# Gated attention: three score banks for the first pass, one for the second, and value products in halves

### What is the reference?

```python
attn = jax.nn.softmax(jnp.einsum('bhnd,bhmd->bhnm', q, k) * scale, axis=-1)
...
gw = jax.nn.softmax(jnp.einsum('bhnd,hmd->bhnm', q, gp) / t, axis=-1)
group_weight = jnp.einsum('bhnm,bhkm->bhnk', gw, gw)
attn = attn * group_weight
attn = attn / (attn.sum(axis=2, keepdims=True) + 1e-08)
out = jnp.einsum('bhnm,bhmd->bhnd', attn, v)
```

### What was edited?

The first pass gets three PSUM banks for its scores and the second pass one (before: two and two). TensorE serves `keys` of a chunk first, then `score` of the chunk after it, then the gate's product of the chunk before. The value products of a tile, 8 in one place before, are made in two halves: the first at the end of the next tile, the second in the second chunk of the tile after that; so w, vs and their sums become rings of three. The loops over heads and over pairs of tiles are unrolled on every engine.

```diff
-    SCORE_A, SCORE_B, GATE, O_BANK = range(0, 2), range(2, 4), range(4, 6), 6
-    NA = len(SCORE_A)
+    SCORE_A, SCORE_B, GATE, O_BANK = range(0, 3), range(3, 4), range(4, 6), 6
+    NA, NB, WB = len(SCORE_A), len(SCORE_B), 3
...
-        w = ph.sb("w", [128, 2, L])
-        vs = ph.sb("vs", [128, 2, dh])
+        w = ph.sb("w", [128, WB, L])
+        vs = ph.sb("vs", [128, WB, dh])
...
-        def bank(first, k, c):
-
-            return ps[:, first[(NC * k + c) % len(first)], 0:chunks[c][1]]
+        def bank(first, t, c):
+
+            return ps[:, first[(NC * t + c) % len(first)], 0:chunks[c][1]]
...
-                    pair(h, 4, two, QT - AHEAD + 4, False)
+                    run(h, 4, two, QT - AHEAD + 4, 2, False)
                 if two:
                     flush(two)
                 if h or one:
                     if one:
                         attend(one)
-                    pair(h, AHEAD, one, 0, True)
-                    with eng.Fori(1, (QT - AHEAD) // 2) as i:
-                        pair(h, AHEAD + 2 * i, one, 2 * i, False)
+                    run(h, AHEAD, one, 0, QT - AHEAD, True)
                 end(h, one, two)
-            def head(n, i=0):
-                return Head(n + 3 * i, n % 3, i + n // 3)
+            def head(n):
+                return Head(n, n % 3, n // 3)
             step(head(0), None, None)
             step(head(1), head(0), None)
-            rounds, left = (nhb - 2) // 3, (nhb - 2) % 3
-            with eng.Fori(0, rounds) as i:
-                for u in range(2, 5):
-                    step(head(u, i), head(u - 1, i), head(u - 2, i))
-            for u in range(nhb - left, nhb):
-                step(head(u), head(u - 1), head(u - 2))
+            for n in range(2, nhb):
+                step(head(n), head(n - 1), head(n - 2))
...
-                rounds = (nhb - 3) // 3
-                with sp.Fori(0, rounds) as i:
-                    for u in range(3):
-                        step(Head(3 * i + u + 1, (u + 1) % 3, None), Head(3 * i + u, u, None), True)
-                for n in range(3 * rounds, nhb - 1):
+                for n in range(nhb - 1):
...
+                def score(h, t, c):
                     pe.wait_ge(s_exped, CHUNKS * h.n + NC * t + (c + 1))
                     for n, (q, k, rows) in enumerate(score_sets):
-                        last = product(bank(SCORE_A, k_, c), q, k, rows, h.buf, t, c, n == 0, n == len(score_sets) - 1)
+                        last = product(bank(SCORE_A, t, c), q, k, rows, h.buf, t, c, n == 0, n == len(score_sets) - 1)
                     last.then_inc(s_scored, 1)
-                def keys(h, t, k_, c):
+                def keys(h, t, c):
                     pe.wait_ge(s_keys_exped, CHUNKS * h.n + NC * t + (c + 1))
                     for n, (q, k, rows) in enumerate(score_sets):
-                        last = product(bank(SCORE_B, k_, c), k, q, rows + (3 if n == 0 else 0), h.buf, t, c, n == 0,
+                        last = product(bank(SCORE_B, t, c), k, q, rows + (3 if n == 0 else 0), h.buf, t, c, n == 0,
                                        n == len(score_sets) - 1)
                     last.then_inc(s_keys_scored, 1)
-                def weights(h, t, k, c):
+                def weights(h, t, c):
                     pe.wait_ge(s_weighted, CHUNKS * h.n + NC * t + (c + 5 - len(GATE)))
-                    product(bank(GATE, k, c), gate[1], gate[0], gate[2], h.buf, t, c, True, True).then_inc(s_gate, 1)
-
-                def values(h, t, k, o, start=False, stop=False):
+                    product(bank(GATE, t, c), gate[1], gate[0], gate[2], h.buf, t, c, True, True).then_inc(s_gate, 1)
+
+                def values(h, t, o):
                     if o == 0:
                         pe.wait_ge(s_values, QT * h.n + t + 1)
+                        if t == 0:
+
+                            pe.wait_ge(s_output_taken, h.n + 1)
                     for g in range(G):
-                        last = pe.matmul(ps[g * dh:(g + 1) * dh, O_BANK + o, 0:OS], vs[:, k, :],
-                                         w[:, k, g * OW + o * OS:g * OW + (o + 1) * OS],
-                                         start=start, stop=stop, skip_group_check=True)
+                        last = pe.matmul(ps[g * dh:(g + 1) * dh, O_BANK + o, 0:OS], vs[:, t % WB, :],
+                                         w[:, t % WB, g * OW + o * OS:g * OW + (o + 1) * OS],
+                                         start=t == 0, stop=t == QT - 1, skip_group_check=True)
                     if o == NO - 1:
                         last.then_inc(s_output, 1)
-                def pair(a, ta, b, tb, opening):
-                    for k in range(2):
-                        first = opening and k == 0
-                        for c in range(NC):
-                            if b:
-                                keys(b, tb + k, k, c)
-                            if a:
-                                score(a, ta + k, k, c)
-
-                            if b and c:
-                                weights(b, tb + k, k, c - 1)
-                            elif b and not first:
-                                weights(b, tb + (k - 1), 1 - k, NC - 1)
-                            if not b:
-                                continue
-                            if c == NC - 1 and not first:
-                                if opening:
-
-                                    pe.wait_ge(s_output_taken, b.n + 1)
-                                for o in range(NO):
-                                    values(b, tb + (k - 1), 1 - k, o, start=opening)
+                def run(a, ta, b, tb, tiles, opening):
+
+                    if a:
+                        score(a, ta, 0)
+                    for n in range(NC * tiles):
+                        k, c = n // NC, n % NC
+                        t = tb + k
+                        if b:
+                            keys(b, t, c)
+                        if a and n + 1 < NC * tiles:
+                            score(a, ta + (n + 1) // NC, (n + 1) % NC)
+                        if not b:
+                            continue
+                        if c:
+                            weights(b, t, c - 1)
+                        elif t:
+                            weights(b, t - 1, NC - 1)
+                        if c == NC - 1 and t >= 1:
+                            values(b, t - 1, 0)
+                        if c == 1 and t >= 2:
+                            values(b, t - 2, 1)
...
-                    weights(two, QT - 1, 1, NC - 1)
+                    weights(two, QT - 1, NC - 1)
+                    values(two, QT - 2, 1)
                     for o in range(NO):
-                        values(two, QT - 1, 1, o, stop=True)
+                        values(two, QT - 1, o)
                 def attend(one):
...
-                act.sem_inc(s_keys_exped, 2)
+                act.sem_inc(s_keys_exped, NB)
...
+                def weigh(h, t, c):
                     n_b = CHUNKS * h.n + NC * t + c
                     if c == 0:
                         dve.wait_ge(s_output, QT * h.n + t + 1)
-                    dve.wait_ge(s_keys_exped, n_b + 3)
+                    dve.wait_ge(s_keys_exped, n_b + NB + 1)
                     dve.wait_ge(s_gate, n_b + 1)
-                    dve.scalar_tensor_tensor(w[:, k, part(c)], bank(GATE, k, c), 1.0,
-                                             e[:, (NC * k + c) % EB, 0:chunks[c][1]], ALU.mult, ALU.mult,
-                                             accum_out=dpart[:, k, c:c + 1]).then_inc(s_weighted, 1)
-
-                def scale_values(h, t, k, step):
+                    dve.scalar_tensor_tensor(w[:, t % WB, part(c)], bank(GATE, t, c), 1.0,
+                                             e[:, (NC * t + c) % EB, 0:chunks[c][1]], ALU.mult, ALU.mult,
...
+                def run(a, ta, b, tb, tiles, opening):
+                    for k in range(tiles):
                         for c in range(NC):
                             if a:
                                 dve.wait_ge(s_scored, CHUNKS * a.n + NC * (ta + k) + (c + 1))
-                                dve.tensor_reduce(nmax[:, ta + k, c:c + 1], bank(SCORE_A, k, c), AX.X, ALU.max,
+                                dve.tensor_reduce(nmax[:, ta + k, c:c + 1], bank(SCORE_A, ta + k, c), AX.X, ALU.max,
                                                   negate=True).then_inc(s_max_taken, 1)
                             if not b:
                                 continue
-                            first = opening and k == 0
-                            if 0 < c <= 3 and not first:
-                                scale_values(b, tb + (k - 1), 1 - k, c - 1)
+                            t = tb + k
+                            if 0 < c <= 3 and t:
+                                scale_values(b, t - 1, c - 1)
                             if c:
-                                weigh(b, tb + k, k, c - 1)
```

(62 more changed lines are left out.)

### Where does the old version spend its time?

The page is one execution under the profiler, slowest core; times in us unless marked ns, Lnnn a source line. Parts: engine busy times, 40 slices in busy tenths (PEclk is TensorE's granted clock), DMA queues, the critical chain, the costliest instruction groups (busy, mean ns, idle before and its releaser), DMA issues. The chain is left out here.

```text
span 9712.0 us, 148866 instructions
## 1 busy us (share of the span) xinstructions
PE 7632.8 (79%) x40308; PEld 3450.9 (36%) x40308; DVE 6865.8 (71%) x13906; ACT 4642.9 (48%) x9120; POOL 1695.9 (17%) x1484
## 2 busy tenths in 40 slices
PE   4956777776684899999999999834655699999994
PEld 2522333333342233333333333322344344444442
DVE  4868999995344688888888888659522466666662
ACT  0273333332123788888888888510247222222230
POOL 0005777773131000000000000031234000000000
PEclk9968999998795799999999999967765799999996
DMA  4146666663363011111111101131532443444425
GB/s 164 44 167 203 195 193 195 192 188 121 136 212 96 2 29 30 30 30 30 30 30 30 30 19 26 65 132 44 235 102 55 94 80 77 89 78 80 86 48 180
DMA packets 427100, 938.97 MB, mean 97 GB/s; under 512 B 140029, under 2 KB 263861, under 8 KB 397688
## 3 DMA queue, kind: packets, MB, share of 16 engines
q1 hardware_dynamic: 421400, 925.71, 33.2%
q10 hardware_dynamic: 5184, 7.08, 0.2%
HBM read 679.86 MB, written 252.72 MB: 96 GB/s over the span
## 5 line engine op out<-in xcount | busy, mean ns | idle before, releaser
L2356 DVE TENSOR_REDUCE at_nmax<-at_ps 128x464 f32 (+3 forms) x2160 | 1371.5, 635 | 404.5 <-PE at_ps L2185 394.7
L2287 ACT ACTIVATE at_junk<-at_ps,at_nmax 128x464 bf16<-128x464 f32 (+1 forms) x2160 | 1394.7, 646 | 395.9 <-DVE at_nmax L2356 362.7
L2332 DVE SCALAR_TENSOR_TENSOR at_w<-at_ps,at_e 128x464 f32<-128x464 f32 (+1 forms) x2160 | 1354.7, 628 | 29.2 <-PE at_ps L2185 23.3
L2284 ACT ACTIVATE at_e<-at_ps 128x464 f32<-128x464 f32 (+1 forms) x2160 | 1185.0, 549 | 142.0 <-PE at_ps L2185 121.5
L2714 ACT ACTIVATE at_w<-at_ps 128x768 f32<-128x768 f32 x648 | 525.6, 811 | 1341.7 <-PE at_ps L2643 1341.6
L799 POOL TENSOR_TENSOR ss_read<-ss_state,ss_cb 128x768 f32<-128x768 f32 x576 | 1043.2, 1811 | 145.9 <-DVE ss_state L926 109.5
L2751 DVE TENSOR_REDUCE at_nmax<-at_ps 128x1 f32<-128x384 f32 x1296 | 682.5, 554 | 398.1 <-PE at_ps L2617 339.9
L871 ACT ACTIVATE ss_ps<-ss_dt,ss_a_rate 128x768 f32<-128x768 f32 x576 | 521.3, 905 | 918.0 <-DVE ss_state L926 911.9
L2185 PE MATMUL at_ps<-at_ka,at_qa 96*128 96x464 bf16 (+1 forms) x2160 | 814.4, 377 | 168.0 <-ACT at_junk L2287 68.3
L834 PE MATMUL ss_ps<-ss_read,ss_idn 128*128 128x512 f32 (+1 forms) x2304 | 841.0, 490 | 34.3 <-POOL ss_read L799 34.3
L2185 PE MATMUL at_ps<-at_qa,at_ka 99*128 99x464 bf16 (+1 forms) x2160 | 783.9, 363 | 73.6 <-ACT at_e L2284 45.2
(11 more groups left out here) (214 smaller groups left out, 11577.4 us busy)
## 6 DMA issues: line engine op xcount, KB each, us to landing
ss_cb<-c_rows SPq DMA_DIRECT2D x1152, 192.0 KB, 3.4
split<-ps_p SPq DMA_DIRECT2D x72, 576.0 KB, 6.1
gn_x<-x SPq DMA_DIRECT2D x12, 2304.0 KB, 18.9
plain<-ps_y SPq DMA_DIRECT2D x24, 1152.0 KB, 4.2
at_rel<-rel_h SPq DMA_DIRECT2D x108, 216.0 KB
xn<-gn_x SPq DMA_DIRECT2D x9, 2304.0 KB, 9.6
at_xs<-split SPq DMA_DIRECT2D x36, 576.0 KB
at_xs<-split SPq DMA_DIRECT2D x36, 432.0 KB
```

Of the source, the lines that this page charges most:

```text
L2284: act.activation(e[:, (NC * k + c) % EB, 0:chunks[c][1]], bank(SCORE_B, k, c), ACT.Exp).then_inc(s_keys_exped, 1)
L2287: act.activation(junk[:, (NC * k + c) % NA, 0:chunks[c][1]], bank(SCORE_A, k, c), ACT.Exp, bias=nmax[:, ta + k, c:c + 1], accum_out=zsum[: ...
L2332: dve.scalar_tensor_tensor(w[:, k, part(c)], bank(GATE, k, c), 1.0, e[:, (NC * k + c) % EB, 0:chunks[c][1]], ALU.mult, ALU.mult, accum_out ...
L2356: dve.tensor_reduce(nmax[:, ta + k, c:c + 1], bank(SCORE_A, k, c), AX.X, ALU.max, negate=True).then_inc(s_max_taken, 1)
```

### How fast was the old version?

| what | value |
|---|---|
| time of the program, median of 3 | 9721.48 us |
| profiled execution, its own time | 9713.73 us |
| its span | 9712.0 us |
| gated attention: first product, first product of the second pass, last value product | 3109.4, 3265.4, 6267.4 us |
| first pass alone / both passes / second pass alone | 3109 to 3265 / 3265 to 6151 / 6151 to 6267 us |
| one tile of both passes in the timeline: maximum of the 448-wide chunk, and the next such | 4703.09 and 4709.86 us |
| mean of L2356 / L2332 on VectorE, L2287 / L2284 on ScalarE | 635 / 628, 646 / 549 ns |
| starts of products that follow one another in the timeline | 4704.44, 4704.63, 4704.83 us |
| 4000 to 4131 us, weight loads of L2185 that wait for "issue" | 11.4 us, 21 times, longest 3.9 us |
| window 5000 to 5131 us: TensorE, VectorE, ScalarE busy | 123.18, 113.17, 112.93 us |

### What was expected?

With both passes, the `keys`-exponential loop (1.31 us a chunk) and TensorE's 1.53 us in chunks with values were to bound the kernel. Terms +87, -48, +43, -25 gave +57 us, 9779 us; predicted 9775, 8 in 10 between 9670 and 9870.

### What happened to the run time?

Slower: a run takes 1.7% more time than it did.

| | median of the runs (lowest to highest) |
|---|---|
| before | 9722.77 us (9720.16 to 9724.34) |
| after | 9890.62 us (9886.95 to 9900.07) |
| ratio | 1.0174, 95% interval 1.0157 to 1.0192 |

The kernel became slower, by 168 us. That is outside the predicted range, which ended at 9870 us, and about three times the predicted loss of 54 us. The profiled execution of after took 9892.29 us, its span is 9890.5 us.

What follows compares the result with a forecast made beforehand.

Steps and rivals of the forecast that it cites:

- The mechanism in a tile: Both passes: with one bank, `keys` waits for the exponential before it; a tile takes 6.99 us, 0.22 more than now.
- Its two sizes: Tile of both passes: 1.31 us for the loop in three chunks, 1.53 us for two chunks with half of the values.
- The step that failed: Stretch with both passes: 0.22 us more a tile over 396 tiles, +87 us, with no term for turns of a head.
- The first pass alone: 120 chunks in 156 us: a third bank should bring 1.30 us a chunk to about 0.90, -48 us.
- the second pass alone: 120 chunks in 114 us: 0.95 us a chunk goes to the loop's 1.31, +43 us.
- Unrolling: Outer loop: takes away a wait for issue of some 3.5 us at each of seven turns, -25 us.
- The way to the other side: Both passes: half-values fit TensorE's 0.33 us slack, tile 6.55 us, 87 us gained, about 9605 us; faster by over 0.2%: 0.28.

### Why the prediction missed

**The main cause of the slowdown is the single PSUM bank of the second pass.** With a second bank added (freed by adding up both halves of the output in one bank, so the output is not the reference's), and everything else of the change kept, the kernel took 9539.9 us in place of 9890.6: the bank costs 351 us, more than the whole loss of 168. The rest of the change together gains: 9539.9 against 9720.9 us of the kernel before, measured beside it. Unrolling has a large part in that: the kernel before with its loops unrolled and nothing else took 9639.8 us, 81 us less.

Some words for what follows. `keys` are the two products that make the second pass's scores of a chunk (464 columns), and the exponential reads them from the bank; `score` are the two of the first pass; 5 chunks are a tile, 18 tiles a head. A steady tile is one in the middle of a head; the turn of a head is where the sum, the logarithm and the turning of a finished first pass are put between the tiles. The values are the products that each tile ends in.

The prediction was 9775 us, 54 us more than before, with a range that ended at 9870. The kernel did become slower, but by 168 us. Point by point:

- *The mechanism in a tile*, that `keys` and the exponential close a loop and that a chunk with values can't be made up, was right. The measured steady tile is 7.06 us against 6.99 predicted and 6.77 before; with the second bank added it is 6.35.
- *Its two sizes* were both off, and that the tile came out so close is luck: they nearly cancelled. The loop was put at 1.31 us, it is 1.22: the hand-over from ScalarE to TensorE was taken as 0.14 us from the end of an activation whose sum is read out by a row of its own behind it (0.19 us, which ends 0.09 us after the activation); counted from the last row it is 0.05 us. A chunk with values was put at 1.53 us, it is 1.71: half of the values was taken as half of 1.11 us, but it takes 0.63 us to the next product, and 0.09 us stand in front of it. Over the stretch with both passes this is 408 tiles x 0.29 = +118 us, against the +87 predicted (which also counted 396 tiles; there are 12 + 22 x 18 = 408).
- *The step that failed* was to count nothing for the turns of a head. The sum multiplied the steady tile and left the places around it as they were. Measured, the 18 tiles of a head take 9.1 us more than before, and 18 steady tiles only 5.2 us: the other 3.9 us a head, 86 us, were put at nothing. With them the forecast would have been some 9861 us.
- *What is in these 3.9 us.* 2.6 us are in the tile behind the logarithm, where TensorE's hole grew from 1.96 to 2.73 us. That tile went from 5.77 to 8.61 us, for two reasons. A stall is no longer made up: before, it is 1.0 us shorter than a steady one; in the changed kernel with its values put back in one piece it takes 7.15 us in the 8 heads of 22 whose products stay fast, no less than a steady tile there (7.17). And the clock fell: in the other 14 heads of that run products took 0.59 in place of 0.36 us and the tile 8.23 to 9.78 us, at least 1.1 us more; in the changed kernel such products follow in all 22 heads (before: in 5), and the granted clock read 0.52 over 3.2 us in the one looked at. An estimate from these tiles: of the 2.84 us, 1.3 are the lost catching-up and the slower steady pace (5.77 to 7.06), and 1.5 the clock, some 34 us over the 22 heads.
- *What stays open.* That the bank is what makes the whole turn dearer is not shown. The turn costs a head 4.2 us more than steady tiles before, 6.2 with nothing but the loops unrolled, 8.0 in the changed kernel, and still 8.1 with the second bank added, where the tile behind the logarithm is short (5.54 us) but a tile two further on is long (7.99 us, with slow products in 17 heads of 22). The bank's 351 us are in the steady tiles (0.71 us each) and where the second pass is alone (50 us).
- *The first pass alone* (-48 us predicted) measured -50, *the second pass alone* (+43) measured +50.
- *Unrolling* was put at -25 us, for seven turns of the outer loop of 3.5 us. Six of them lie in the stretch with both passes and took 3.5 to 4.1 us each, 23 us together; unrolled, they are gone. Mean less sum of medians of a head's 18 tiles, which also holds what the clock does behind the logarithm from head to head, went from 1.6 to 0.3 us a head, 27 us. That loops also cost a tenth of a microsecond at two hand-overs in each tile was missed; with it, unrolling the kernel before was worth 81 us. In the changed kernel it is already inside the measured tile of 7.06 us.
- The sum with measured terms: -50 + 118 + 86 - 27 + 50 = +177 us, against 178.5 between the spans.
- *The way to the other side*, that half of the values fits into the loop's slack, did not happen: the exponential was done at 4719.05 us and TensorE came back from the values at 4719.53, 0.48 us too late.

Putting the values back in one piece made the kernel slower (9926.4 us), so the halves are not a cause. Giving the second pass its second bank at the first pass's expense made it much slower too (10188.8 us), because in the new order the `score` of the next chunk stands ahead of the gate's product and the values in TensorE's queue, and without the first pass's third bank TensorE waits at it (0.30 us in the chunk looked at). One bank for the second pass in the old kernel cost 710 us (10430.1 us): with the three banks and the order of the change it costs 351.

Two pages read with this. The Trainium skill, "Perfetto Trace Analysis", section Optimization Strategy, says that the same gap repeating on the engine that should be saturated can mean that SBUF or PSUM has too few buffers for the next tile. The trace agrees: weight loads waited 520 times in 1000 us for the one bank, and one more bank took 351 us away. The Trainium skill, "TensorE: Matmul & The Clock Gate", section Single matmul latency, gives (398 + N) / 2.4 ns for one bf16 product over 128 rows at full clock; for 464 columns that is an estimate of 359 ns. The rows here, products over 96 and 99 rows, have 0.36 us. This latency is inside the loop (`keys` to its exponential, 0.60 us), though products that follow one another start 0.195 us apart.

### What carries over to other kernels?

When a buffer count goes to one, look for the loop that it closes (producer, reader, producer again) and add its hand-overs. Then ask of every longer piece of work on either engine whether it fits into that loop's slack: what doesn't is paid in full. Then count the turns of the outer loop by themselves: a stall that the run-ahead used to make up is no longer made up (the tile behind it took 8.61 us here, in place of 5.77, about half of the growth from the lower clock). When banks are moved between two users, a test that adds a bank from nowhere (two results on top of each other) tells the price of that bank, where swapping them back changes two things at once.

### What did the runs show of the hardware?

- Loops cost more than their turns. In the looped kernel the queues of TensorE, VectorE and ScalarE compute register values between waits (rows FUSED_REGOPS of 46 to 71 ns on VectorE's queue), and the hand-overs from TensorE to VectorE and from VectorE to ScalarE on the critical chain took 0.14 to 0.15 us; unrolled, those rows are gone and the hand-overs took 0.03 to 0.04 us. The one from ScalarE to TensorE, counted from the end of the row that reads out the sum, was 0.05 us in both. That the register rows are what makes the difference was not tested by itself.
- Half of a tile's value products (4 float32 products, printed as 8) took 0.63 us to the next product, the whole (8, printed as 16) 1.11 us: two halves cost 0.15 us more than the whole.
- A hole of 2.73 us on TensorE, behind a stretch at 1.00, was followed by about 3 us at a granted clock of 0.52; one of 1.96 us in the kernel before was followed by 1.00. But the length of the hole alone doesn't decide: products of 0.59 us followed the hole at the logarithm in 1 of 22 heads where it was 1.56 us (second bank added), in 5 and in 9 where it was 1.96 (before, and before unrolled), in 14 where it was 2.13 (the changed kernel, values in one piece) or 2.58 (one bank in the old kernel), and in all 22 where it was 2.73.
